# Graph attention and GRU cells: the final cells without the multiplication by reciprocal denominators

## The edit

The final cells read the numerators as they are: the loads of `f_den` per chunk, the multiplication `scaled` on VectorE, TensorE's wait for it, GpSimd's store of ones and SyncE's waits for that are gone. The general path gets a pass of its own ahead of the final cells, which loads each chunk's stored numerators, multiplies them by the reciprocals and stores them back. The buffers `f_den` move to the end of the stage's memory, and the first loads of the final cells on the general path are no longer issued ahead of its end.

```diff
--- before.py
+++ after.py
@@ -256,13 +256,13 @@
         f_hn = [last(CH).rearrange("p (t n) -> p t n", t=4) for _ in range(2)]
         WD = N // P
         den_c = last(4 * HEADS * WD).rearrange("p (g n) -> p g n", g=4)
-        f_den = [last(3 * CH).rearrange("p (h n) -> p h n", h=3) for _ in range(2)]
         q_tail = at[0]
         assert at[0] + 2 * 3 * CH + 3 * 4 * P <= 3 * T * BW // 4
         f_es = [last(CH) for _ in range(2)]
         f_r, f_z, f_t, f_n = ([last(CH) for _ in range(2)] for _ in range(4))
         f_o = [[last(CH) for _ in range(2)] for _ in range(2)]
         fin = last(N).rearrange("p (t n) -> p t n", t=T)
+        f_den = [last(3 * CH).rearrange("p (h n) -> p h n", h=3) for _ in range(2)]
         assert at[0] <= NBLK * T * BW // 4
 
 
@@ -342,7 +342,8 @@
         rw_used = sem("rw_used")
         tile_out = sem("tile_out")
         tile_stored = [sem(f"tile_stored{i}") for i in range(2)]
-        ones_out = sem("ones_out")
+        scaled_ok = sem("scaled_ok")
+        scaled_out = [sem(f"scaled_out{i}") for i in range(2)]
         gchain = sem("gchain")
         agg_out = sem("agg_out")
         flag_max = sem("flag_max")
@@ -439,7 +440,7 @@
 
         dve_at, count = {}, 0
         for c in range(-1, NCH + 1):
-            for part, of, n in (("pre0", c, 2), ("rows", c - 1, 4), ("out0", c, 3), ("pre1", c, 2), ("scaled", c + 1, 1), ("out1", c, 4)):
+            for part, of, n in (("pre0", c, 2), ("rows", c - 1, 4), ("out0", c, 3), ("pre1", c, 2), ("out1", c, 4)):
                 if 0 <= of < NCH:
                     count += n
                     dve_at[part, of] = count
@@ -545,10 +546,6 @@
                     sp.wait_ge(f_dve, dve_at["rows", c - 2])
                 sp.dma_start(f_hn[c % 2], h_dram[4 * c:4 * c + 4, :, 0:P].rearrange("r p n -> p r n")).then_inc(hn_in[c % 2], 16)
 
-            def denominators(c):
-
-                sp.dma_start(f_den[c % 2], rden_dram[c:c + 1].broadcast_to([P, HEADS, CH])).then_inc(d_in[c % 2], 16)
-
             def half_loads(half):
 
                 p = slice(half * P // 2, (half + 1) * P // 2)
@@ -577,12 +574,7 @@
                 sp.dma_start(pw_sb, gat_w.rearrange("h p n -> p h n")).then_inc(fw_in, 16)
                 sp.dma_start(gb_sb, gru_b).then_inc(fw_in, 16)
                 half_loads(0)
-                for c in range(2):
-                    chunk_loads(c)
-                    row_loads(c)
                 half_inverted(0)
-                denominators(0)
-                denominators(1)
 
                 sp.wait_ge(s.stage_out, NCH * STORES)
             def finals_weights():
@@ -604,23 +596,27 @@
                     sp.dma_start(agg_dram[t // 4, :, :, t % 4 * P:t % 4 * P + P].rearrange("h p n -> p h n"), agg_out_sb[t % 2]).then_inc(tile_stored[t % 2], 16)
 
             with sp.If(has_neg != 0):
-                sp.wait_ge(ones_out, 16)
                 attention_loads(S[2], 2)
                 loads_ahead(S[2], 2)
                 half_loads(1)
                 half_inverted(1)
+                for c in range(NCH + 1):
+                    if c < NCH:
+                        if c >= 2:
+                            sp.wait_ge(scaled_out[c % 2], 16 * (c // 2))
+                        sp.dma_start(f_num[c % 2], agg_dram[c, 0:3].rearrange("h p n -> p h n")).then_inc(d_in[c % 2], 16)
+                        sp.dma_start(f_den[c % 2], rden_dram[c:c + 1].broadcast_to([P, HEADS, CH])).then_inc(d_in[c % 2], 16)
+                    if c:
+                        sp.wait_ge(scaled_ok, c)
+                        sp.dma_start(agg_dram[c - 1, 0:3].rearrange("h p n -> p h n"), f_num[(c - 1) % 2]).then_inc(scaled_out[(c - 1) % 2], 16)
+                for i in range(2):
+                    sp.wait_ge(scaled_out[i], 16 * NCH // 2)
             with sp.Else():
                 gathered_attention()
-                sp.wait_ge(ones_out, 16)
                 for i in range(2):
                     sp.wait_ge(tile_stored[i], 16 * T // 2)
-                for c in range(2):
-                    chunk_loads(c)
-                    row_loads(c)
-                    denominators(c)
-            for c in range(2, NCH):
+            for c in range(NCH):
                 chunk_loads(c)
-                denominators(c)
                 row_loads(c)
             out_v = out.rearrange("(t p) n -> p t n", p=P)
             for q in range(NCH):
@@ -696,7 +692,6 @@
                 pool.wait_ge(idx_ok, n + 1)
                 for q in range(FIRST[tiles[0]], FIRST[tiles[-1] + 1]):
                     pool.indirect_dma_start(edge_a[:, q:q + 1], None, adj_flat, bass.IndirectOffsetOnAxis(ap=adj_at[:, q:q + 1], axis=0)).then_inc(ea_in, 16)
-            pool.dma_start(rden_dram.rearrange("c h (i p) -> (c h i) p", p=P), ones_keep[0:NCH * HEADS * CH // P, :]).then_inc(ones_out, 16)
             pool.wait_ge(flag_ok, 1)
             has_neg = pool.value_load(flag[0:1, 0:1], min_val=0, max_val=1)
 
@@ -1388,7 +1383,6 @@
                 nc.tensor.matmul(bank[2][:, :], gw_sb[:, 2, :], f_node[s], start=True, stop=True)
                 nc.tensor.matmul(bank[3][:, :], gw_sb[:, 5, :], f_ht[s], start=True, stop=True).then_inc(f_mm, 1)
 
-                pe.wait_ge(f_dve, dve_at["scaled", c])
                 pe.wait_ge(f_act, act_at(c, "r0"))
                 for h in range(HEADS):
                     mm = nc.tensor.matmul(bank[0][:, :], pw_sb[:, h, :], f_num[s][:, h, :], start=(h == 0), stop=(h == HEADS - 1))
@@ -2018,6 +2012,9 @@
                 attention(S[2], 2)
                 invert(0)
                 invert(1)
+                for c in range(NCH):
+                    dve.wait_ge(d_in[c % 2], (c // 2 + 1) * 16 * 2)
+                    nc.vector.tensor_tensor(f_num[c % 2], f_num[c % 2], f_den[c % 2], ALU.mult).then_inc(scaled_ok, 1)
             with dve.Else():
                 gathered_attention()
             dve.wait_ge(fw_in, 48)
@@ -2031,13 +2028,6 @@
                 done[0] += 1
                 ins.then_inc(f_dve, 1)
                 dve.wait_ge(f_dve, done[0])
-
-            def scaled(c):
-
-                s = c % 2
-                dve.wait_ge(f_in[s], (c // 2 + 1) * 16 * 3)
-                dve.wait_ge(d_in[s], (c // 2 + 1) * 16)
-                step(nc.vector.tensor_tensor(f_num[s], f_num[s], f_den[s], ALU.mult))
 
             def pre(c, i):
 
@@ -2071,16 +2061,13 @@
                 step(ins)
                 statistics(c, fin)
 
-            scaled(0)
             for c in range(NCH):
                 pre(c, 0)
                 if c:
                     rows(c - 1)
                 cell_out(c, 0)
                 pre(c, 1)
-                if c + 1 < NCH:
-                    scaled(c + 1)
-                else:
+                if c + 1 == NCH:
                     variance(0, T - 4)
                 cell_out(c, 1)
 
```

## What the kernel has to compute

```python
x = _layernorm(x + gnn0(x, x2, adj, adj, ...))      # two products adj @ x, three-layer MLPs, a merge
# second layer: h = x, node_adj = edge_adj = adj
node_support = node_adj_norm @ h                     # diagonal taken out
edge_output = gru_cell(node_support, h, edge_Wih, edge_Whh, ...)
for each of 3 heads:
    hW = h @ W
    att = softmax(where(edge_adj > 0, e_plus, where(edge_adj < 0, e_minus, NEG_INF)), axis=1)
    edge_support += (att * edge_adj) @ hW
node_output = gru_cell(edge_support / 3, h, node_Wih, node_Whh, ...)
x = _layernorm(x + de[:, None] * edge_output + dn[:, None] * node_output)

# gru_cell(x, h): r = sigmoid(ir + hr); z = sigmoid(iz + hz); n = tanh(inn + r * hn)
#                 return (1 - z) * n + z * h
```

## Where the time went without the edit

| | before |
|---|---|
| median of 3 runs | 1246.96 us (1246.1 to 1251.85) |
| profiled execution | 1251.18 us, its span 1249.5 us |
| granted TensorE clock over the span | 0.818 |
| TensorE busy | 900.7 us (72%) |
| VectorE busy | 795.5 us (64%) |
| ScalarE busy | 635.5 us (51%) |
| GpSimd busy | 317.0 us (25%) |
| final cells: first product of chunk 0 to the end | 1114.2 to 1249.5 us |

### Profiler output for the unedited kernel

How to read it: one execution, slowest core, us unless ns; L and a number is a source line. 1 busy time by engine, 2 the same in 40 slices (tenths; PEclk the granted TensorE clock), 3 DMA queues, 4 the chain that set the end, 5 groups by cost and what they waited for, 6 DMA issues and landing times.

```text
span 1249.5 us, 16075 instructions
## 1 busy us (share of the span) xinstructions
PE 900.7 (72%) x3986; PEld 580.7 (46%) x3986; DVE 795.5 (64%) x2664; ACT 635.5 (51%) x1328; POOL 317.0 (25%) x447
## 2 busy tenths in 40 slices
PE   8999999999993123222199870694788888759994
PEld 6787777787771111111046750354454444324441
DVE  5676776776775888787602517567555565617878
ACT  6888888898882112111174100683466566623332
POOL 2000000000003077766430006860444534200000
PEclk9999999999996555555599875795867888879997
DMA  7777777776760001000020916240122323253542
GB/s 217 228 235 226 228 233 216 239 236 215 234 204 1 29 19 28 18 18 14 27 70 1 148 40 184 54 96 9 39 52 63 72 64 81 70 187 104 194 156 67
DMA packets 102802, 144.31 MB, mean 115 GB/s; under 512 B 17489, under 2 KB 75361, under 8 KB 102609
## 3 DMA queue, kind: packets, MB, share of 16 engines
q1 hardware_dynamic: 93424, 133.38, 36.0%
q0 software_dynamic: 9312, 10.21, 4.5%
HBM read 122.64 MB, written 20.91 MB: 115 GB/s over the span
## 4 chain that ended last, share of the span: by engine, by line
PE 47%; DVE 26%; DMA 12%; issue 5%; ACT 5%; POOL 4%; SPq 1%; DVEq 0%; ACTq 0%; POOLq 0%
PE bank L1169 7%; PE bank L1012 7%; PE bank L1014 6%; PE bank L1013 6%; DMA ring<-a_tiles 4%; PE bank L1088 4%; DVE low L1466 3%; POOL codes L730 3%; PE bank L1351 2%; DVE low L1463 2%; PE bank L1159 2%; DMA codes<-rden_dram 2%; DVE weights L1678 2%; PE bank L1322 2%; DMA r_dram<-low 2%
## 5 line engine op out<-in xcount | busy, mean ns | idle before, releaser
L1012 PE MATMUL bank<-a_parts,x_parts 128*128 128x512 f32 x512 | 204.4, 399 | 8.0 <-DVE a_parts L1437 7.8
L730 POOL DMA_INDIRECT codes<-h_dram,e_sc x139 | 161.7, 1164 | 164.0 <-PE bank L1169 113.5
L1014 PE MATMUL bank<-a_parts,x_parts 128*128 128x512 f32 x512 | 200.6, 392 | 0.0
L1013 PE MATMUL bank<-a_parts,x_parts 128*128 128x512 f32 x512 | 200.6, 392 | 0.0
L1437 DVE TENSOR_TENSOR a_parts<-ring,a_parts 128x512 fp32r<-128x512 f32 x256 | 165.5, 688 | 41.0 <-ACT a_parts L751 38.1
L751 ACT ACTIVATE a_parts<-ring 128x512 fp32r<-128x512 f32 x256 | 147.2, 623 | 37.4 <-DMA ring<-a_tiles 33.9
L698 POOL DMA_INDIRECT e_sc<-adj_flat,ring x139 | 133.8, 962 | 115.2 <-DVEq L1579 72.1
L1169 PE MATMUL bank<-high,codes 128*128 128x512 f32 x278 | 145.2, 683 | 5.5 <-ACT codes L959 5.4
L753 ACT ACTIVATE codes<-ring 128x1024 f32 (+1 forms) x128 | 133.4, 1042 | 0.0
L936 ACT ACTIVATE high<-ring,v 128x128 f32<-128x128 f32 x417 | 125.1, 386 | 8.0 <-DVE v L1779 8.0
L1012 PEld LDWEIGHTS bank<-a_parts,x_parts 128*128 128x128 f32 x512 | 96.7, 189 | 39.4 <-DVE a_parts L1437 18.7
(11 more groups left out here) (236 smaller groups left out, 1424.4 us busy)
## 6 DMA issues: line engine op xcount, KB each, us to landing
ring<-a_tiles SPq DMA_DIRECT2D x128, 512.0 KB, 4.3
low<-xx SPq DMA_DIRECT2D x128, 128.0 KB, 3.5
agg_dram<-codes SPq DMA_DIRECT2D x32, 256.0 KB, 2.7
codes<-agg_dram SPq DMA_DIRECT2D x8, 768.0 KB, 7.1
codes<-rden_dram SPq DMA_DIRECT2D x8, 768.0 KB, 8.6
codes<-r_dram SPq DMA_DIRECT2D x1, 4448.0 KB, 20.6
h_dram<-low SPq DMA_DIRECT2D x14, 256.0 KB, 8.1
e_sc<-adj_flat,ring POOLq DMA_INDIRECT x139
```

What stands on the lines that cost most here:

```text
L730: pool.indirect_dma_start(he_all[:, HE_AT[b] + g, :], None, h_dram[0:T].rearrange("t p c -> (t p) c"), bass.IndirectOffsetOnAxis(ap=source ...
L1012: nc.tensor.matmul(o, x_low_part, a_high_part, start=False, stop=True, skip_group_check=True)
L1013: nc.tensor.matmul(o, x_high_part, a_low_part, start=False, stop=True, skip_group_check=True)
L1014: mm = nc.tensor.matmul(o, x_high_part, a_high_part, start=False, stop=True, skip_group_check=True)
```

## Timing with the edit

Run time went down by 0.78%.

| | before | after |
|---|---|---|
| median, 7 runs each, timed together | 1249.01 us (1246.1 to 1254.13) | 1240.54 us (1236.15 to 1243.86) |
| ratio after / before, 95% interval | | 0.9922 [0.9894, 0.9950] |
| profiled execution / its span | 1251.18 / 1249.5 us | 1243.86 / 1242.2 us |
| first product of the final cells | 1114.20 us | 1113.37 us |
| its last product ends | 1229.72 us | 1222.41 us |

The kernel is faster by 8.5 us by the medians (the interval of the ratio says 6 to 13 us). Of the 7.3 us between the two spans, 115.5 - 109.0 = 6.5 us lie in the stretch in which TensorE goes through the 8 chunks. The other 0.8 us were there before this stage began. The ratio is estimated over the runs and is not the quotient of the two medians, which would be 0.9932.

The account below looks back on a forecast made before the run. The prediction took TensorE to bound the final cells' steady part, pausing only for chunk loads. Pauses of 5.2 us plus 1 us at the start gave 6.2 us off 1247.0, about 1241.0 us, range 1236.5 to 1245.5.

Parts of the forecast that it names:

- TensorE sets the pace, and only its waits for loads can come back: Final cells' steady part: TensorE busy 14.7 to 16.0 of each 16 us, its only waits there being on chunk loads.
- The whole 5.2 us of pauses come back: Final cells after the first chunk: TensorE's load waits, 16.5 - 11.3 = 5.2 us, vanish entirely.
- The ring goes by the numerators' landing, the multiplication lengthens it by 1 us, the denominators share the DMA engines: Second cell's end, load issue, numerators landing 7.01 us later; dropping multiplication shortens this about 1 us, 768 KB leave DMA.
- About 1 us at the stage's start: Start of the final cells: fewer bytes in flight bring the first numerators 0 to 2 us earlier, say 1.
- Nothing from the store of ones and its wait, nothing from the tail: Store of ones and its wait lie far ahead of use, gaining nothing; the tail after TensorE's last product stays.
- Slower if the earlier loads meet the row loads: Final cells: earlier loads meet row loads' output, land later; 1 us more wait per chunk costs 7 us, 1254 us; slower 0.04.

## Afterwards

### Why the prediction was right, and where it was off

The kernel before multiplied each chunk's attention numerators by broadcast ones (the place of the denominators) before TensorE used them; the change takes out this multiplication on VectorE and the loads of the ones. The forecast was 1241.0 us against 1247.0; measured were 1240.54 against 1249.01 us, ratio 0.9922 [0.9894, 0.9950].

**Main cause.** TensorE paused at five of the seven borders between the 8 chunks of the final cells, because the next chunk's numerators came too late into the one of two buffer sets that VectorE had to release first. TensorE's own work is 13.3 us per chunk. VectorE did its 1.77 us multiplication ahead of the four steps (2.9 us) that end in the release. At three of the five pauses it had before that also waited for the next chunk's ones, which took over 8 us from issue to landing; such a turn from release to release took 14.4 to 15.0 us. At the other two it had not waited, and the release 6.3 us after TensorE's end of the chunk, 0.9 us of issue and 6.9 to 7.4 us of landing were already more than 13.3 us. The length of the stage (first product of the final cells to the last) showed it. The change shortened it from 115.5 to 109.0 us. So did dropping the multiplication with VectorE's wait for the ones, all ones still loaded (109.0 us; 1238.69 us beside 1245.79 us for the kernel before), and so did a third set of load buffers with nothing removed (109.1 us; 1237.85 us beside 1245.79 us).

**"TensorE sets the pace, and only its waits for loads can come back": right.** The 14.1 us of VectorE work that went away were not worth their sum. With the third buffer set the kernel did all of this work, and TensorE had no pause.

**"The whole 5.2 us of pauses come back": right in kind, too small.** No pause is left, but the stage fell by 6.5 us. The prediction counted the waits and not the break in the pipelining that comes with each: the chain of waits counts 1.12 us for the first pair of products after a pause, in the flow 0.86 us. With five pauses that makes 5.2 + 5 x 0.26 = 6.5 us.

**"The ring goes by the numerators' landing, the multiplication lengthens it by 1 us, the denominators share the DMA engines": right as far as it goes, one link missing.** This describes the two pauses ahead of which VectorE did not wait. At the other three VectorE's own wait for the ones stood ahead of the release, which the prediction left out: in the steady part VectorE waited so five times, 30.7 - 23.7 = 7.0 us, and four of these waits delayed a release, to 7.4 to 8.0 us after TensorE's end of the chunk in place of 6.3 us. The 1 us is confirmed: with the multiplication kept and the ones loaded only for the first two chunks, the buffers came free 6.3 us after TensorE's end of the first chunk, 5.3 us without the multiplication, and the stage was 111.2 us. So of the 6.5 us, 4.3 hung on the later loads of the ones, by VectorE's waits and by the numerators' slower landing together, and the last 2.2 on the multiplication. How the 4.3 us divide was not tested; that the landing had a part shows at the first border with a pause, where the release came 6.3 us after TensorE's end of the chunk in both kernels: with the ones beside them the numerators took 6.9 us and TensorE paused for 0.75 us, without them 6.6 us and 0.49 us. With the multiplication and the wait gone the sharing cost nothing: the numerators took 6.8 us to land with all ones loaded, 6.4 us without, and TensorE never paused in either.

**"About 1 us at the stage's start": missed.** The first numerators landed 7.06 us after their issue, 7.20 us before: 0.1 us. The ones had been issued behind them, and 0.5 us of issue saved there only moved the next chunk's loads forward, which were early anyway.

**The sum.** Its two terms add up to 6.2 us, which from 1247.0 gives 1240.8, written as about 1241.0. That 6.2 lies near the 6.5 + 0.1 us of the traces is in part luck: one term was 1.3 us too small, the other 0.9 us too large. So is the nearness of 1241.0 to 1240.54 us, as the kernel before measured 2.0 us more than the 1247.0 us from which the forecast went.

**"Nothing from the store of ones and its wait, nothing from the tail": in line with the trace.** From the last product to the end the profiles show 19.8 us before and after. The stages ahead of the final cells were not tested by themselves: the final cells began at 1114.20, 1113.37, 1110.64, 1108.63 and 1105.64 us in the five profiled executions, in kernels that hardly differ ahead of them. So the 2 us between the change of the medians (8.5 us) and that of the stage (6.5 us) stay unexplained, and are within the interval.

**"Slower if the earlier loads meet the row loads": they met, and it did not cost.** The row loads (each chunk's rows for the residual) were issued 3.2 us after the numerators, which were still on their way. Yet the numerators landed in 6.4 us in place of 7.1 by the median, the row loads in 4.1 in place of 7.6 us; with the multiplication and the wait dropped but all ones still loaded, the row loads took 6.9 us.

The multiplication's 1.76 us for 1536 columns agree with the Trainium skill, "VectorE: DVE Perf Modes", section on the TRN2 errata: its formula for an fp32 addition of two tensors, (N + 151) / 0.96 ns, gives 1.757 us as an estimate. The Trainium skill's "Perfetto Trace Analysis", section Optimization Strategy, reads the same gap repeating on an engine that should be saturated as a possible lack of buffers; here five pauses of about 1 us did repeat, and a third set of buffers removed them all.

### What to carry to other kernels

In a double-buffered stage, follow every ring from the release of a buffer over the issue and the landing to the next release, and compare one turn with the bounding engine's work for as many chunks as the turn carries: here 14.4 us beside 13.3 for one chunk, and 28.15 us beside 26.6 for two. Look for a wait for the next chunk's data that stands in program order ahead of the steps that free this chunk's buffers: it ties the next release to the next chunk's loads, even on an engine with time to spare. Removing the wait with the work behind it, or adding a buffer, brought back all of the stage's loss here. Moving the wait behind the release was not tried. Nor were two smaller changes that the code and the trace suggest. One is an earlier release: SyncE waits for the last of the four steps, though by the code only the first of them reads a load buffer, and the other three take 2.2 us. The other is a later wait: TensorE waits for all three loads of a chunk before its first product, but its first six pairs of products read only the two small ones, which land in 2.7 and 3.6 us by the median, and the first product on the numerators starts 5.4 us later (1164.10 - 1158.68). Count a pause of TensorE with the overlap lost at it (here 0.26 us beside about 1 us). Where the start of a stage wanders by several us from profile to profile, compare the length of the stage beside the medians.

### What was not expected of the hardware

A pause of TensorE cost more here than the idle time that its row gives. The timeline of the kernel before (start us, us; in brackets the idle time before):

```profile
1144.09 1.12 PE L1386 MATMUL bank<-codes 128*128 128x512 f32 x2 [0.75 <-DMA codes<-agg_dram]
...
1158.68 1.12 PE L1386 MATMUL bank<-codes 128*128 128x512 f32 x2 [1.01 <-DMA codes<-agg_dram]
...
1172.10 1.02 PE L1386 MATMUL bank<-codes 128*128 128x512 f32 x2
```

From the second to the third line, with no pause before the third, 13.42 us pass; from the first to the second 14.59 us, 1.17 more with an idle time of 1.01 us. In the flow a pair is listed with 1.02 us and the next starts 0.86 us after it, so 0.16 us of overlap are lost at a pause, and the first pair after it is listed with 0.10 us more. The ends of products are modelled in these records, so how the 0.26 us divide between the two is the profile's reading; their sum fits the 6.5 us by which the stage fell.
